# Cross-attention with unfused values: V and the output projection as two products, the projection last in each iteration in banks apart from the scores, its additions first in the next, sums copied by ScalarE

## The edit

Values and projection are no longer fused. V = context times Wv is made for a pair in the odd iterations (`b_v`, four chunks of 512 columns); `b_o` multiplies it with the transposed weights into banks 4 and 5; ScalarE copies the sums to OT (`b_oT`); `b_y` projects them as the last product of the iteration, one half of the rows into bank 1 and the other into bank 4. VectorE adds the two banks to x as its first work of the next iteration (`b_add_y`); the bias is added to x ahead, by GpSimd (`add_bo`). Wo is loaded in self-attention's iteration 1, once as it is and once with its halves swapped, and Wv is split in halves beside Wq and Wk. The router's products use bank 7 in place of 4.

```diff
-        vo_hi, vo_lo = sb("vo_hi", [CD, NVO, HW], F32R), sb("vo_lo", [CD, NVO, HW], F32R)
...
+        xwv_hi, xwv_lo = sb("xwv_hi", [CD, W], F32R), sb("xwv_lo", [CD, W], F32R)
+        xwo_sb = sb("xwo_sb", [P, NBLK, D])
+        xwo_swap = sb("xwo_swap", [P, NBLK, D])
+        sg = sb("sg", [P, 2, HID])
...
-            return 1 if g == G - 1 else 4
+            return 1 if g == G - 1 else 7
...
-        def b_u(copy, eng, t, p, c):
...
+        def b_v(copy, eng, t, c):
+            p, h = c // 2, c % 2
+            eng.wait_ge(b["v"], 2 * t + c + 1)
+            if later(t + p, 2):
+                eng.wait_ge(b["o"], 2 * (t + p - 1))
+            for n in range(PB):
+                v = copy(VBD[h * SEQ:(h + 1) * SEQ, p, n, :, 0:DH],
+                         bank[CHUNK_BANK[c]][n * SEQ:(n + 1) * SEQ, :].rearrange("k (a d) -> k a d", a=NBLK))
+            v.then_inc(b[f"v{c}"], 1)
+        def b_oT(copy, eng, t, h):
+            eng.wait_ge(b["o"], 2 * t + h + 1)
+            if later(t, 1):
+                eng.wait_ge(b["y"], 2 * t)
+            copy(OT[:, :, h * SEQ:(h + 1) * SEQ], bank[4 + h][:, :].rearrange("d (a q) -> d a q", a=NBLK))\
+                .then_inc(b[f"oT{h}"], 1)
...
+            def add_bo(t):
+                if t == 0:
+                    pool.wait_ge(w_cross, 16)
+                pool.wait_ge(b["xs"], t + 1)
+                nc.gpsimd.tensor_tensor(X[:, t, :], X[:, t, :], bo_sb[:, :], ALU.add).then_inc(b["xb"], 1)
...
+                fresh = p == 1 and has(i)
                 if pair:
                     c_hi(i, 0)
                     c_hi(i + 1, 1)
...
                 stage_of(lambda t, q: b_exp(t, q, 0), i, p, 1)
                 if pair:
                     b_q(i, 1)
-                if p == 1 and has(i):
-                    b_u(nc.scalar.copy, act, i - 1, 0, 0)
                 stage_of(lambda t, q: b_pT(t, q, 1), i, p, 2)
                 stage_of(lambda t, q: b_exp(t, q, 1), i, p, 1)
+                if pair:
+                    b_q(i, 2)
+                    b_q(i, 3)
+                for h in range(2):
+                    stage_of(lambda t, q: b_oT(nc.scalar.copy, act, t, h), i, p, 2)
                 if p == 1 and has(i + 1):
                     load_ctx(i + 1)
                 if pair:
-                    b_q(i, 2)
-                    b_q(i, 3)
                     b_k(nc.scalar.copy, act, i, 0)
                     b_k(nc.scalar.copy, act, i, 2)
-                if p == 1 and has(i):
-                    b_u(nc.scalar.copy, act, i - 1, 0, 2)
+                if fresh:
+                    for c in (0, 2, 3):
+                        b_v(nc.scalar.copy, act, i - 1, c)
                 if (g := due(i, T_at)) is not None:
                     route_T(g)
-                if p == 1 and has(i):
-                    for c in (0, 1, 2, 3):
-                        b_u(nc.scalar.copy, act, i, 1, c)
...
-            def b_add_y(t, p, bk=1):
-                dve.wait_ge(b["y"], t + 1)
-                V.tensor_tensor(r1[:, :], bank[bk][:, 0:D], X[:, bass.ds(t, 1), :].rearrange("q a d -> q (a d)"),
-                                ALU.add).then_inc(b["r"], 1)
+            def b_add_y(t, p):
+                dve.wait_ge(b["y"], 2 * (t + 1))
+                dve.wait_ge(b["xb"], t + 1)
+                if later(t, 1):
+                    dve.wait_ge(b["rb"], t)
+                V.tensor_tensor(r1[:, :], bank[4][:, 0:D], X[:, t, :], ALU.add).then_inc(b["r"], 1)
+                dve.wait_ge(b["r"], t + 1)
+                if later(t, 2):
+                    dve.wait_ge(b["x2"], t - 1)
+                V.tensor_tensor(r2[:, p, :], bank[1][:, 0:D], r1[:, :], ALU.add).then_inc(b["rb"], 1)
...
-                V.tensor_tensor(r2[:, :], r1[:, :], bo_sb[:, :], ALU.add).then_inc(b["rb"], 1)
...
+                stage_of(b_add_y, i, p, 3)
+                stage_of(lambda t, q: b_max(t, q, 0), i, p, 1)
                 if p == 0 and i <= T:
                     stage_of(b_tail_b, i, p, 4)
-                stage_of(lambda t, q: b_max(t, q, 0), i, p, 1)
                 if pair:
                     c_lo(i, 0)
                     c_lo(i + 1, 1)
...
                     x_lo2(i + 1, 0)
                     x_lo2(i + 2, 1)
                 stage_of(lambda t, q: b_max(t, q, 1), i, p, 1)
-                if p == 1 and has(i):
-                    stage_of(b_add_y, i, p, 3)
-                    b_u(V.tensor_copy, dve, i - 1, 0, 1)
-                    stage_of(b_sum, i, p, 1)
-                    b_u(V.tensor_copy, dve, i - 1, 0, 3)
-                    stage_of(b_stats, i, p, 3)
+                stage_of(b_stats, i, p, 3)
+                stage_of(b_sum, i, p, 1)
+                if fresh:
+                    b_v(V.tensor_copy, dve, i - 1, 1)
                 else:
-                    stage_of(b_add_y, i, p, 3)
-                    stage_of(b_stats, i, p, 3)
-                    stage_of(b_sum, i, p, 1)
                     stage_of(b_tail_b, i, p, 3)
...
-            def vo_product():
...
-            def b_uv(t, p, c):
...
+            def b_v(t, c):
+                p, h = c // 2, c % 2
+                pe.wait_ge(b[f"kT{c}"], t // 2 + 1)
+                if c == 3:
+                    pe.wait_ge(b["xlo"], min(t + 4, T))
+                cols = slice(h * HW, (h + 1) * HW)
+                three(bank[CHUNK_BANK[c]][:, :], cT_hi[:, p, :], cT_lo[:, p, :], xwv_hi[:, cols], xwv_lo[:, cols])\
+                    .then_inc(b["v"], 1)
...
-                    pe.wait_ge(b["pT"], 2 * (t - 1))
+                    pe.wait_ge(b["oT1"], t - 1)
...
+                if c == 0 and later(t, 1):
+                    pe.wait_ge(b["r"], t)
...
-            def b_y(t, p, bk=1):
+            def b_o(t, p):
                 pe.wait_ge(b["pT"], 2 * (t + 1))
-                for c in range(NVO):
-                    pe.wait_ge(b[f"u{c}"], t + 1)
-                if later(t, 1):
-                    pe.wait_ge(b["r"], t)
+                for h in range(2):
+                    pe.wait_ge(b[f"v{2 * p + h}"], t // 2 + 1)
                 for k in range(NBLK):
-                    for s in range(PB):
-                        m = M(bank[bk][s * SEQ:(s + 1) * SEQ, 0:D], PT[:, k * P + s * SEQ:k * P + (s + 1) * SEQ],
-                              VBD[:, p, s, k, :], start=(k == 0), stop=(k == NBLK - 1))
-                m.then_inc(b["y"], 1)
+                    for h in range(2):
+                        r = slice(h * DH, (h + 1) * DH)
+                        for s in range(PB):
+                            half = s if h == 0 else 1 - s
+                            m = M(bank[4 + h][half * DH:(half + 1) * DH, k * SEQ:(k + 1) * SEQ], VBD[r, p, s, k, 0:DH],
+                                  PT[r, k * P + s * SEQ:k * P + (s + 1) * SEQ], start=True, stop=True)
+                        if k == NBLK - 1:
+                            m.then_inc(b["o"], 1)
+            def b_y(t, p):
+                for h in range(2):
+                    pe.wait_ge(b[f"oT{h}"], t + 1)
+                if t == 0:
+                    pe.wait_ge(w_xo, 48)
+                if later(t, 1):
+                    pe.wait_ge(b["rb"], t)
+                lo, hi = slice(0, DH), slice(DH, P)
+                even, odd = slice(0, SEQ), slice(SEQ, 2 * SEQ)
+                for k in range(NBLK):
+                    g = dict(start=(k == 0), stop=(k == NBLK - 1))
+                    M(bank[1][0:SEQ, 0:D], OT[lo, k, even], xwo_sb[lo, k, :], **g)
+                    m0 = M(bank[1][SEQ:P, 0:D], OT[lo, k, odd], xwo_swap[lo, k, :], **g)
+                    M(bank[4][0:SEQ, 0:D], OT[hi, k, odd], xwo_sb[hi, k, :], **g)
+                    m1 = M(bank[4][SEQ:P, 0:D], OT[hi, k, even], xwo_swap[hi, k, :], **g)
+                m0.then_inc(b["y"], 1)
+                m1.then_inc(b["y"], 1)
...
-                if p == 0 and has(i):
+                pair = p == 0 and has(i)
+                fresh = p == 1 and has(i)
+                if pair:
                     b_q(i, 0)
                     b_q(i, 1)
                 if p == 1 and has(i + 1):
                     bx_T(i + 1, 0)
                     bx_T(i + 2, 1)
-                if p == 1 and has(i):
-                    b_uv(i - 1, 0, 0)
-                    b_uv(i - 1, 0, 1)
+                if fresh:
+                    b_v(i - 1, 0)
                 stage_of(lambda t, q: b_pT(t, q, 1), i, p, 2)
-                if p == 0 and has(i):
-                    for c in (2, 3):
-                        b_q(i, c)
+                if pair:
+                    b_q(i, 2)
+                    b_q(i, 3)
+                if fresh:
+                    b_v(i - 1, 1)
+                    b_v(i - 1, 2)
+                stage_of(b_o, i, p, 2)
+                if pair:
                     for c in range(4):
                         b_k(i, c)
-                if p == 1 and has(i):
-                    for c in (2, 3):
-                        b_uv(i - 1, 0, c)
+                if fresh:
+                    b_v(i - 1, 3)
```

(80 more changed lines are left out.)

17 lines of the change are left out of this document (removed).

## The computation

```python
x = layernorm(x + self_attention(x))                      # 16 heads of 64, causal
# cross-attention:
q = (x @ Wq).reshape(b, n, 16, 64).transpose(0, 2, 1, 3)       # Wq 128 x 1024
k = (context @ Wk).reshape(b, -1, 16, 64).transpose(0, 2, 1, 3) # Wk 96 x 1024
v = (context @ Wv).reshape(b, -1, 16, 64).transpose(0, 2, 1, 3) # Wv 96 x 1024
attn = softmax(einsum('bhid,bhjd->bhij', q, k) * 64 ** -0.5)
out = einsum('bhij,bhjd->bhid', attn, v).transpose(0, 2, 1, 3).reshape(b, n, 1024)
x = layernorm(x + out @ Wo + bo)                          # Wo 1024 x 128
x = layernorm(x + top2_of_8_experts(x))                   # router, gated FFN of 256
```

## Baseline

| | |
|---|---|
| time, median of 3 runs | 852.74 us (847.9 to 854.68) |
| the profiled execution: own time, span | 850.53 us, 848.8 us |
| mean granted TensorE clock | 0.978 |
| PE busy | 771.6 us (91%) |
| DVE busy | 631.2 us (74%) |
| ACT busy | 594.0 us (70%) |
| POOL busy | 452.2 us (53%) |
| chain that ended last, by engine | PE 44%, issue 21%, POOL 14%, DVE 7%, ACT 7%, DMA 6% |
| POOL, weights times reciprocal sums, L567 | 32 of 1903 ns |

### Its profile

The page is one execution under the profiler, slowest core; times in us unless marked ns, Lnnn a source line. Parts: engine busy times, 40 slices in busy tenths (PEclk is TensorE's granted clock), DMA queues, the critical chain, the costliest instruction groups (busy, mean ns, idle before and its releaser), DMA issues.

```text
span 848.8 us, 26463 instructions
## 1 busy us (share of the span) xinstructions
PE 771.6 (91%) x9205; PEld 646.3 (76%) x9237; DVE 631.2 (74%) x1898; ACT 594.0 (70%) x1444; POOL 452.2 (53%) x440
## 2 busy tenths in 40 slices
PE   3889999999999998999999999999999798969985
PEld 2677777877877866788888888888888687869862
DVE  3877778778878875777878787878789856746635
ACT  2677778878888875777777777777777657646635
POOL 5457676776776762222353535363534256765643
PEclk9699999999999999999999999999999899999999
DMA  8399999900000000000000000000000256767846
GB/s 288 74 137 136 139 138 135 108 6 0 0 0 0 0 3 1 7 10 7 6 25 14 26 10 29 10 25 13 23 16 23 69 147 194 225 197 228 246 137 227
DMA packets 69505, 65.30 MB, mean 77 GB/s; under 512 B 5689, under 2 KB 54972, under 8 KB 69280
## 3 DMA queue, kind: packets, MB, share of 16 engines
q1 hardware_dynamic: 62592, 51.42, 31.9%
q0 software_dynamic: 4736, 10.12, 3.4%
q10 hardware_dynamic: 2080, 2.49, 0.9%
HBM read 35.88 MB, written 28.58 MB: 76 GB/s over the span
## 4 chain that ended last, share of the span: by engine, by line
PE 44%; issue 21%; POOL 14%; DVE 7%; ACT 7%; DMA 6%; SPq 1%; POOLq 0%; ACTq 0%; DVEq 0%
PE bank L1687 7%; PE bank L1487 5%; POOL rq L530 5%; PE bank L1489 5%; PE bank L1488 5%; PE bank L1791 4%; POOL PR L535 3%; PE bank L1675 3%; PE bank L1662 2%; PE bank L1563 2%; ACT VBD L391 2%; PE bank L1571 2%; DMA w_now<-in_wl 2%; PE bank L1801 2%; ACT PT L797 2%
## 5 line engine op out<-in xcount | busy, mean ns | idle before, releaser
L391 ACT COPY VBD<-bank 64x512 f32<-64x512 f32 x192 | 111.1, 579 | 28.7 <-PE bank L1489 26.0
L567 POOL TENSOR_TENSOR PR<-PR,rL 128x1024 f32<-128x1024 f32 x32 | 60.9, 1903 | 110.3 <-DVE rL L1114 110.1
L530 POOL TENSOR_TENSOR rq<-ssq,mhalf 128x17 f32<-128x17 f32 x32 | 99.1, 3096 | 19.4 <-DVE ssq L963 18.9
L535 POOL TENSOR_TENSOR PR<-PR,rL 128x1024 f32<-128x1024 f32 x32 | 60.9, 1904 | 82.6 <-DVE rL L994 82.6
L627 POOL DMA_INDIRECT zbuf<-PT,KT x71 | 69.8, 983 | 42.7 <-ACT PT L889 22.9
L1791 PE MATMUL bank<-xT,w_now 128*128 128x128 f32 x568 | 79.1, 284 | 7.2 <-DMA w_now<-in_wl 6.3
L619 POOL DMA_INDIRECT xbuf<-xg,slot x64 | 64.8, 1013 | 34.5 <-DVE xg L1283 22.0
L1791 PEld LDWEIGHTS bank<-xT,w_now 128*128 128x128 f32 x568 | 71.4, 197 | 9.6 <-issue 5.9
L881 ACT ACTIVATE early<-bank,b_now 128x128 f32<-128x128 f32 x142 | 44.3, 364 | 37.9 <-PE bank L1791 37.2
L1687 PE MATMUL bank<-VBD,PT 128*64 128x128 f32 x1024 | 64.7, 280 | 3.1 <-ACT PT L797 3.1
L1417 DVE SCALAR_TENSOR_TENSOR stage<-bank,b_now,early 128x128 f32<-128x128 f32 x142 | 43.2, 346 | 31.2 <-ACT early L881 20.6
(11 more groups left out here) (243 smaller groups left out, 2301.8 us busy)
## 6 DMA issues: line engine op xcount, KB each, us to landing
w_now<-in_wl SPq DMA_DIRECT2D x71, 256.0 KB
xbuf<-blank SPq DMA_DIRECT2D x1, 17160.0 KB, 140.5
KT<-xbuf SPq DMA_DIRECT2D x71, 65.0 KB
VBD<-zbuf SPq DMA_DIRECT2D x4, 512.0 KB, 5.0
out<-X SPq DMA_DIRECT2D x8, 256.0 KB, 2.3
cT<-in_ctxT ACTq DMA_DIRECT2D x16, 96.0 KB, 2.0
zbuf<-PT,KT POOLq DMA_INDIRECT x71
wl_sb<-in_wl POOLq DMA_DIRECT2D x1, 1024.0 KB, 9.4
```

The costliest lines, as they stand in the source:

```text
L391: u = copy(VBD[h * SEQ:(h + 1) * SEQ, p, s, lo:lo + blocks, :], bank[CHUNK_BANK[c]][s * SEQ:(s + 1) * SEQ, :].rearrange("k (a d) -> k a d" ...
L530: nc.gpsimd.tensor_tensor(rq[:, :], ssq[:, :], mhalf[:, 0:HEADS + 1], ALU.pow).then_inc(a["pow"], 1)
L535: nc.gpsimd.tensor_tensor(v, v, rL[:, p, :].unsqueeze(2).broadcast_to([P, HEADS, SEQ]), ALU.mult)\
L567: nc.gpsimd.tensor_tensor(v, v, rL[:, p, :].unsqueeze(2).broadcast_to([P, HEADS, SEQ]), ALU.mult)\
```

## Forecast, written ahead of the run

TensorE was taken as the bound in cross-attention; 0.3 us a pair won (5 us in all), about 3 us won at the start and 1 to 2 us lost at the end gave 846 us, range 837 to 857.

## Timing with the edit

Change in run time: +3.1%.

The changed kernel takes 881.21 us (median of 10 runs, 871.0 to 885.24) beside 852.51 us of the kernel before (10 runs, 845.7 to 859.03): a ratio of 1.0313, interval 1.0265 to 1.0361. That ratio leaves out runs over 1.5% above the fastest of their kernel, the profiled one among them; the two medians stand 28.7 us apart. It is slower by 3.1%, and outside the forecast range.

The account below looks back on a forecast made before the run.

Parts of the forecast that it names:

- The saving on TensorE: Cross-attention stage: TensorE's products net 0.6 us less a pair of tiles; 0.3 us a pair taken as won, 5 us in all.
- The 0.9 us of gaps a pair: Cross-attention stage before the change: TensorE's idle gaps, 0.9 us a pair, some of which were to go.
- neither ScalarE nor VectorE becomes the bound: Cross-attention stage: ScalarE loses 6 value copies and gains 4 copies of sums a pair, VectorE loses 2 copies; neither bounds.
- The wait at the copies of the sums: Odd iterations, between the two products: one value chunk covers only 0.7 us, so TensorE waits about 0.7 us a pair.
- The strongest slower way: Copies of sums queue behind ScalarE's exponentials in both iterations: 1 us more a pair, 868 us; slower in all 0.20.
- Start: Start of the kernel: the fused product (32 records) and its split leave TensorE's way, about 3 us won.
- End: End of the kernel: the longer chain of the last tiles costs 1 to 2 us.

## Review

### Why the prediction was wrong

The main cause of the measured outcome: once in four tiles the router leaves VectorE some 3 us of work at the end of an iteration, and the change put the addition that frees a bank behind it and made TensorE's next transposes wait for that bank. TensorE sat idle 2.3 us, and its clock fell to half for 3.4 or 6.9 us. These iterations took 15.1 to 16.3 us where they had taken 11.1, six times, 29.0 of the 33.8 us by which the traces differ. With the router's work moved behind the reductions of the next iteration and nothing else altered, the changed kernel took 845.1 us beside 847.2 us of the kernel before, 0.998 where the change alone gave 1.031.

- **The saving on TensorE, 0.6 us a pair of tiles, of which 0.3 was taken as won: right in kind, and undersized.** The new product of values and weights took 1.09 us as forecast, and the projection took as long as the old product (1.98 against 1.97 us). With the router's chain out of the way four tiles take 42.0 us against 43.5 us fused: 0.8 us a pair. In the changed kernel the new waits outweighed it. The 0.9 us of gaps a pair that the sum started from measure 0.8 (12.3 us from 340 to 660 us).
- **The step that failed: that neither ScalarE nor VectorE becomes the bound, since both lose copies.** VectorE was judged by its busy time, which did fall. It never was the bound on average (57 of 80 us busy), but it was for 3 us where the addition stood behind the router's work. The sum looked for new waits only at ScalarE's copies between the two products. It had no term for the new wait of the transposes on the addition; seven such waits, of 2.3 to 3.2 us, stand in the trace. It also passed over the value products (2.8 us) that had stood between the router's scores and the next tile's scores, and that the change took away: in the fused kernel TensorE had these, the scores, the transposes and the queries to run while VectorE did its router work.
- **The wait at the copies of the sums, 0.7 us in odd iterations: there, at less than half its size.** In the changed kernel, 340 to 660 us, TensorE waited 0.3 us before the projection, 13 times, 4.0 us in all.
- **The strongest slower way, copies queueing behind the exponentials in both iterations, 868 us: wrong in its mechanism and too low.** In odd iterations the copies of the sums started 0.03 us after their product. In one of two even ones they started up to 1.5 us after it, behind copies of queries and not behind exponentials, and the key products covered that.
- **Start, 3 us won by the fused product that is no longer made: not seen.** The first scores began at 335.2 us against 333.7 us. Over all profiled kernels they began at 329.1 to 335.2 us unfused and at 328.1 to 335.1 us fused.
- **End, 1 to 2 us lost to the longer chain of the last tiles: mis-sized.** From the last scores to the end it was 9.0 us more, with the seventh wait, 3.2 us, and slow products in it; without the wait on the addition it was still 5.6 us more.
- **The clock was left out of the sum.** With the addition put ahead of the router's work the changed kernel took 857.4 us; with a wait of TensorE put back by itself in that kernel, idle time in the stage rose by only 4 us, but the kernel took 874.8 us, as the time at half clock went from 3 to 34 us. The Trainium skill, "TensorE: Matmul & The Clock Gate", Part 1, has the gate set by how busy TensorE has been and an idle TensorE at 1.2 GHz; with gaps of 2.1 to 2.3 us in the stage the traces agree, and with gaps of 0.9 to 1.7 us between full iterations the clock stayed at 2.4 GHz.

The 29.0 us can be split by an estimate from the trace. Of 6.9 us at half clock 5.9 fall behind the gap and can cost half of that, 2.9 us; with the gap of 2.33 us that is 5.2 us, and four such iterations took 5.1 us more than the 11.2 us that they take with the addition and the router's work both moved. In the two with 3.4 us at half clock the sum is 2.3 + 1.7 = 4.0 us, and they took 3.9 and 4.0 us more. No run held the gap and kept the clock, so the split is not shown by experiment. What stays open is the 5 us at the end, which no run took apart. That with the router's work later the fused kernel itself became 1% slower shows that this move helps the unfused form and not the fused one.

### What to carry to other kernels

When a change moves a short operation to the front of the next iteration, read what its engine has queued at the end of this one, in the rarest kind of iteration too, and not its mean load: whatever waits for the short operation waits for all of that. Where a change takes work away from the bounding engine, ask which wait of another engine that work had covered. And price a gap in TensorE with what comes after it: here a gap of 2.3 us cost an iteration 3.9 to 5.1 us, one of 1.45 us cost 1.7 us, both against the 11.2 us of an unfused iteration without the gap.

### What the runs showed of the hardware

The clock fell in, or up to 1.4 us behind, gaps of 2.1 to 2.3 us in the unfused kernel and of 4.3 us in the fused one, and at half clock 256-column products started every 0.21 us in place of 0.12 us. Between full iterations it did not fall with gaps of 0.9 to 1.7 us.

The length of the gap alone does not decide it. In the kernel before, at the start of the stage, it fell behind a gap of 1.17 us between two value products (granted clock 0.85 from 342 to 344 us and 0.50 from 344 to 346). With the addition early and the idle time put back, it stayed at 1.00 from 678 to 684 us around a gap of 2.31 us.

VectorE's queue kept strictly to its order: the addition, ready at 453.2 us, ran right behind the router's last operation at 457.14 us. The Trainium skill, "PSUM — Partial Sum Buffer", section "Engine vs sequencer instructions", calls that engine's queue strict FIFO, and this trace agrees.

GpSimd's arithmetic slows VectorE's subtractions beside it, and the bias addition is more of such arithmetic. In the changed kernel, VectorE and GpSimd at the same time:

```profile
483.29 1.77 DVE L1095 TENSOR_TENSOR cT_lo<-cT,cT_hi 96x128 fp32r<-96x128 f32 x2
```

```profile
483.24 0.83 POOL L358 TENSOR_TENSOR xs<-X,ones 128x128 f32<-128x128 f32 x2
484.04 0.87 POOL L561 TENSOR_TENSOR X<-X,bo_sb 128x128 f32<-128x128 f32 x2
```

Two subtractions of 96x128 took 1.77 us, to just after GpSimd's end at 484.91 us. From 380 to 620 us one took 537 ns on average, where it took 284 ns in the kernel before, in which these hardly met any of GpSimd's arithmetic. Beside GpSimd's issue of DMAs they kept their 0.28 us. The kernel before has the same effect at 320 us, where two took 1.90 us beside two other GpSimd operations. TensorE was busy for all of 481 to 487 us, so this case cost no time that the trace shows.
